# Pairing the query halves of one key block in the attention steps of a fused layer, with a second query buffer

**Profile.** One profiled execution on the slowest core, in us unless ns is written; L12 is line 12 of the kernel. 1 busy time (PEld: TensorE's weight loads), 2 busy tenths in 40 slices (PEclk: granted clock), 3 DMA queues, 4 the chain that ended last, 5 costly groups with the idle time before them and its releaser, 6 DMA issues.

```text
span 347.4 us, 13369 instructions
## 1 busy us (share of the span) xinstructions
PE 328.3 (95%) x5363; PEld 171.8 (49%) x5363; DVE 236.7 (68%) x655; ACT 298.9 (86%) x530; POOL 218.4 (63%) x260
## 2 busy tenths in 40 slices
PE   5988999999999999999999999999998999999995
PEld 5567433322322355555665555555554656543333
DVE  7998769685088528983499538983598637990483
ACT  1867797899899999999999989999898989998980
POOL 8446900776773166977888787878776697972000
PEclk9999999999999999999999999999999999999999
DMA  7386899941356636766585946765676645232222
GB/s 172 75 269 142 278 182 268 278 135 54 90 152 162 114 88 168 145 172 109 137 155 104 220 100 157 144 168 105 143 153 148 128 97 136 54 52 61 74 62 60
DMA packets 75930, 47.86 MB, mean 138 GB/s; under 512 B 31206, under 2 KB 70310, under 8 KB 75851
## 3 DMA queue, kind: packets, MB, share of 16 engines
q1 hardware_dynamic: 68315, 41.65, 47.3%
q0 software_dynamic: 6640, 4.69, 10.1%
q10 hardware_dynamic: 912, 0.66, 1.0%
HBM read 34.15 MB, written 13.02 MB: 136 GB/s over the span
## 4 chain that ended last, share of the span: by engine, by line
PE 39%; DVE 16%; DMA 14%; ACT 13%; POOL 9%; issue 6%; SPq 1%; ACTq 0%; POOLq 0%; DVEq 0%
PE ps L1404 14%; PE ps L1326 14%; DMA sum_dram<-ytok,meta 13%; ACT probs L801 12%; PE ps L1350 5%; DVE ps L976 4%; POOL sum_dram L663 4%; PE ps L1364 2%; POOL gated L681 2%; POOL gated L679 2%; PE ps L1228 2%; DVE xn_row L864 2%; POOL hid L686 2%; DVE probs L921 1%; PE ps L1383 1%
## 5 line engine op out<-in xcount | busy, mean ns | idle before, releaser
L801 ACT ACTIVATE probs<-ps 128x512 f32<-128x512 f32 x384 | 201.9, 609 | 18.9 <-DVE ps L976 14.1
L1404 PE MATMUL ps<-q_aug,k_aug 128*32 128x512 bf16 x2048 | 160.9, 381 | 5.7 <-issue 0.9
L1326 PE MATMUL ps<-probs,v_aug 128*32 128x512 f32 x1024 | 132.8, 592 | 0.7 <-ACT probs L801 0.7
L1404 PEld LDWEIGHTS ps<-q_aug,k_aug 128*32 128x32 bf16 x2048 | 53.0, 95 | 117.3 <-ACT probs L801 75.7
L976 DVE SCALAR_TENSOR_TENSOR ps<-ps,ndelta,toep 128x256 f32<-128x256 f32 (+2 forms) x160 | 74.4, 513 | 38.8 <-PE ps L1404 37.7
L663 POOL DMA_INDIRECT sum_dram<-ytok,meta x39 | 61.9, 1587 | 34.5 <-DMA sum_dram<-ytok,meta 26.8
L976 DVE SCALAR_TENSOR_TENSOR ps<-ps,toep 128x384 f32<-128x384 f32 (+2 forms) x160 | 64.4, 449 | 20.8 <-PE ps L1404 20.3
L805 ACT ACTIVATE probs<-ps 128x1024 f32<-128x1024 f32 x64 | 63.5, 1029 | 8.4 <-PE ps L1404 8.4
L679 POOL TENSOR_TENSOR gated<-room,gv_sb 128x256 f32<-128x256 f32 x39 | 47.2, 1211 | 7.8 <-ACT room L809 7.8
L651 POOL DMA_INDIRECT xslot_dram<-xn_row,slot x32 | 31.1, 972 | 26.1 <-DVE wtop L963 16.9
L1326 PEld LDWEIGHTS ps<-probs,v_aug 128*32 128x32 f32 x1024 | 32.9, 110 | 20.4 <-ACT probs L801 1.6
(11 more groups left out here) (140 smaller groups left out, 216.4 us busy)
## 6 DMA issues: line engine op xcount, KB each, us to landing
w_ring<-in_w_t SPq DMA_DIRECT2D x39, 256.0 KB, 2.9
w_ring<-in_w_t SPq DMA_DIRECT2D x39, 128.0 KB, 3.0
q_aug<-parts_dram SPq DMA_DIRECT2D x144, 32.0 KB
k_aug<-parts_dram SPq DMA_DIRECT2D x48, 96.0 KB
toep<-ext_dram SPq DMA_DIRECT2D x4, 768.0 KB, 6.7
parts_dram<-room SPq DMA_DIRECT2D x8, 384.0 KB, 3.7
xslot_dram<-free_row SPq DMA_DIRECT2D x1, 2535.0 KB, 16.7
room<-xslot_dram SPq DMA_DIRECT2D x36, 64.0 KB
```

The costliest lines, as they stand in the source:

```text
L801: act.activation(p[:, j2 * CHUNK:(j2 + 1) * CHUNK], ps[:, 2 * (h % 2) + j2, :], ACT.Exp, scale=QSCALE).then_inc(probs_ready, 1)
L1326: last = mm(ps[32 * h:32 * h + VROW, PV_BANKS[c], :], v_aug[:, b * BLOCKS + j, at:at + VROW], probs[:, (g % 2) * HG + h, j2 * CHUNK:(j2 + ...
L1404: last = mm(ps[strip:strip + 32, 2 * (h % 2) + j2, :], k_aug[:, h, j * P + strip:j * P + strip + 32], q_aug[:, h, c * CHUNK:(c + 1) * CHUN ...
```

**Starting point.**

| what | us |
|---|---|
| median of 3 runs (lowest, highest) | 348.97 (348.02, 349.4) |
| the profiled execution's own time | 349.18 |
| its span | 347.4 |
| PE busy | 328.3 |
| ScalarE busy | 298.9 |
| VectorE busy | 236.7 |
| GpSimd busy | 218.4 |

**Computes.**

```python
xn = layernorm(x)
# attention: q, k, v of 16 heads
scores = einsum('bihd,bjhd->bhij', q, k) / sqrt(8)
rel = clip(i - j + 128, 0, 256)          # beyond 128 positions the bias is constant
attn = softmax(scores + rel_bias[rel])
a = einsum('bhij,bjhd->bihd', attn, v).reshape(B, S, D) @ W_out + b_out
# experts
topv, topi = top_k(xn @ Wg.T, 2); w = softmax(topv)
h = silu(xn @ W1[e].T + b1[e]) * (xn @ W2[e].T + b2[e])
y = sum over the two experts e of w[e] * (h @ W3[e].T + b3[e])
out = x + a + y
```

**Change tried.** Iterations 1 to 6 take one key block against both query halves in a step, where before it was two key blocks against one half; iterations 0 and 7 keep the old pairing. In every step the near banks are made first (the smaller first), and the exponentials read the far bank first. With the new pairing, steps 0, 1, 2, 5, 6 and 7 of an iteration have one near bank of two per head, and steps 3 and 4 have two; no step of iterations 1 to 6 has none, so line 805's double instruction is used in iterations 0 and 7 only. The queries get a second buffer, loaded a whole iteration ahead. The score matmuls contract over 81 rows instead of 128, and VectorE's two memsets of the unused rows at the start are gone. The expert tiles run in steps 16 to 56 without 29 and 45. The scatter is spread over steps 5 to 12 (before, 5 to 13) and its second half starts per eight tiles; the routing weights are made earlier; the widening of the tile marks (hot_cols) moves from the slot computation to step 10; GpSimd multiplies the two gate halves before it waits for the tanh.

```diff
+TILE_STEPS = [s for s in range(16, 57) if s not in (29, 45)]
+KROWS = FAR_B_ROW + PARTS
-SCATTER = {(0, 5): (0, range(0, 6)), (0, 6): (0, range(6, 9)), (0, 7): (0, range(9, 12)), (1, 0): (0, range(12, 16)),
-           (1, 1): (1, range(0, 3)), (1, 2): (1, range(3, 6)), (1, 3): (1, range(6, 9)), (1, 4): (1, range(9, 12)),
-           (1, 5): (1, range(12, 16))}
+SCATTER = {5: [(0, 0, 8), (0, 8, 9)], 6: [(0, 9, 12)], 7: [(0, 12, 15)], 8: [(0, 15, 16), (1, 0, 3)], 9: [(1, 3, 5)],
+           10: [(1, 5, 8), (1, 8, 9)], 11: [(1, 9, 12)], 12: [(1, 12, 16)]}
+def units(s):
+    it, g = s // GROUPS, s % GROUPS
+    if 0 < it < ITERS - 1:
+        return [(0, g), (1, g)]
+    return [(g // PAIRS, 2 * (g % PAIRS)), (g // PAIRS, 2 * (g % PAIRS) + 1)]
+def near_in(s):
+    return [max(0, hi - lo) for lo, hi in (near_blocks(c, j) for c, j in units(s))]
+def near_order(s):
+    sizes = near_in(s)
+    return [x for x in sorted(range(2), key=lambda x: sizes[x]) if sizes[x]]
+def scores_order(s):
+    near = near_order(s)
+    return near + [x for x in range(2) if x not in near]
+def exp_order(s):
+    near = near_order(s)
+    return [x for x in range(2) if x not in near] + near
...
-        q_aug = sb("q_aug", [P, HG, SEQ], BF16)
+        q_aug = sb("q_aug", [P, 2, HG, SEQ], BF16)
...
+            def load_next_q(it):
+                b, hg, buf = it // NHG, it % NHG, it % 2
...
+                if g == 0:
+                    if it > 0:
+                        sp.wait_ge(scores_ready, s * 2 * HG)
+                    else:
+                        load_far(1, rows_next)
+                    load_next_q(it + 1)
...
-                if isinstance(m, int) and m == -2:
-                    sp.wait_ge(scattered, 16 * TOPK * TILES)
+                if it * GROUPS + g == TILE_STEPS[0] - 2:
+                    for done, n in zip(scattered, (BLOCKS, BLOCKS, TILES)):
+                        sp.wait_ge(done, 16 * n)
                     load_tokens(0)
...
-            for ring in (k_aug, q_aug):
-                dve.memset(ring[64:P].rearrange("p h t -> p (h t)").bitcast(F32), 0.0).then_inc(ring_clear, 1)
...
                 for h in range(HG):
-                    for j2 in range(2):
-                        if not (first == 2 and h < 2):
-                            pe.wait_ge(probs_ready, it * BANKS + (g * HG + h) * 2 + j2 - 3)
-                        j = 2 * jp + j2
+                    for x in scores_order(s):
+                        if h >= 2:
+                            pe.wait_ge(probs_ready, exp_count(s, h - 2, x))
+                        elif s > 0:
+                            pe.wait_ge(probs_ready, exp_count(s - 1, h + 2, x))
+                        c, j = units(s)[x]
                         for strip in range(0, P, 32):
-                            last = mm(ps[strip:strip + 32, 2 * (h % 2) + j2, :], k_aug[:, h, j * P + strip:j * P + strip + 32],
-                                      q_aug[:, h, c * CHUNK:(c + 1) * CHUNK], start=True, stop=True, tile_position=(0, strip))
+                            last = mm(ps[strip:strip + 32, 2 * (h % 2) + x, :], k_aug[0:KROWS, h, j * P + strip:j * P + strip + 32],
+                                      q_aug[0:KROWS, it % 2, h, c * CHUNK:(c + 1) * CHUNK], start=True, stop=True, tile_position=(0, strip))
```

More of the change, by code:

```diff
@@ L102 @@
 assert GROUPS % RING == 0 and HALVES == 2
-assert MOE_FIRST + ETILES + DRAIN < ITERS * GROUPS - PAIRS
+assert len(TILE_STEPS) == ETILES and TILE_STEPS[-1] + DRAIN < ITERS * GROUPS - PAIRS - 1
 def far_is_delta(j, c):
@@ L119, in near_parts, with near_blocks, scores_count, exp_count @@
     return out
[L122 to L133, removed]
-NEAR_GROUPS = [g for g in range(GROUPS) if near_parts(g // PAIRS, g % PAIRS)]
[L137 to L149, removed]
+NEAR_GROUPS = [g for g in range(GROUPS) if near_parts(g // PAIRS, g % PAIRS)]
+def units(s):
[3 more added lines that the diff above has]
+    return [(g // PAIRS, 2 * (g % PAIRS)), (g // PAIRS, 2 * (g % PAIRS) + 1)]
+def near_blocks(c, j):
+    return max(j - 1, 4 * c), min(j + 2, 4 * c + 4)
+def near_in(s):
[9 more added lines that the diff above has]
+    return [x for x in range(2) if x not in near] + near
+def scores_count(s, h, x):
+    return (s * HG + h) * 2 + scores_order(s).index(x) + 1
+def exp_count(s, h, x):
+    return (s * HG + h) * 2 + exp_order(s).index(x) + 1
+def near_count(s, h, x):
+    return sum(len(near_order(s2)) for s2 in range(s)) * HG + h * len(near_order(s)) + near_order(s).index(x) + 1
+def last_group(it, c):
+    for s in range(it * GROUPS, (it + 1) * GROUPS):
+        if (c, BLOCKS - 1) in units(s):
+            return s, units(s).index((c, BLOCKS - 1))
+SAVE_STEP = {(it, c): last_group(it, c)[0] + (1 if last_group(it, c)[1] == 0 else 2) for it in range(ITERS) for c in range(HALVES)}
+def tile_of(it, g, lag=0):
+    s = it * GROUPS + g - lag
+    return TILE_STEPS.index(s) if s in TILE_STEPS else None
 def layer_kernel(nc, x, w_qkv, b_qk, b_v, w_out, b_out, consts, rel_t, wg_t, w12_t, w3_t, b123, out):
@@ L319, in layer_kernel @@
         hot_ready, b12_ready, b12_saved = sem("hot_ready"), sem("b12_ready"), sem("b12_saved")
-        zeros_ready, slots_clear, scattered = sem("zeros_ready"), sem("slots_clear"), sem("scattered")
+        zeros_ready, slots_clear = sem("zeros_ready"), sem("slots_clear")
+        scattered = [sem(f"scattered{i}") for i in range(3)]
         gen_toep_loaded, gen_reloaded = sem("gen_toep_loaded"), sem("gen_reloaded")
@@ L328, in layer_kernel @@
         q_loaded = [sem(f"q_loaded{i}") for i in range(HALVES)]
+        q_next = [sem(f"q_next{i}") for i in range(2)]
         v_placed = sem("v_placed")
@@ L333, in layer_kernel @@
         tok_loaded = [sem(f"tok_loaded{i}") for i in range(2)]
-        w3_loaded = [sem(f"w3_loaded{i}") for i in range(RING)]
+        w3_loaded = [sem(f"w3_loaded{i}") for i in range(W3S)]
         w12_loaded = [sem(f"w12_loaded{i}") for i in range(RING)]
@@ L475, in next_rows @@
             def next_rows(it, g):
[L477 to L485, removed]
+                s = it * GROUPS + g
+                if g == 0:
[4 more added lines that the diff above has]
+                    load_next_q(it + 1)
+                for half in range(HALVES):
+                    if g == max(s2 % GROUPS for s2 in range(it * GROUPS, (it + 1) * GROUPS) if any(j // PAIRS == half for c, j in units(s2))):
+                        sp.wait_ge(scores_ready, (s + 1) * 2 * HG)
+                        load_k(it + 1, half)
             def load_tokens(n):
@@ L641, in _, with scatter @@
             pool.wait_ge(ids_ready, 1)
[L643 to L650, removed]
+            def scatter(k, t0, t1):
+                if k == 1 and t0 % BLOCKS == 0:
+                    cols = slice(t0, t0 + BLOCKS)
+                    pool.wait_ge(scattered[t0 // BLOCKS], 16 * BLOCKS)
+                    pool.tensor_copy(xn_row[:, cols, D + 1], wtop[:, cols, 1]).then_inc(weights_ready, 1)
+                    pool.wait_ge(weights_ready, 2 + t0 // BLOCKS)
+                for t in range(t0, t1):
                     pool.indirect_dma_start(out=xslot_dram, out_offset=bass.IndirectOffsetOnAxis(ap=slot[:, k, t:t + 1], axis=0),
-                                            in_=xn_row[:, t, :], in_offset=None).then_inc(scattered, 16)
+                                            in_=xn_row[:, t, :], in_offset=None).then_inc(scattered[2 if k else t // BLOCKS], 16)
             def sum_tile(m):
@@ L677, in hidden @@
                 first, second = gv_sb[:, r, 0:DFF], gv_sb[:, r, DFF:GV]
+                pool.wait_ge(gv_saved, m + 1)
+                pool.tensor_tensor(gated[:, r, :], first, second, ALU.mult).then_inc(hid_chain, 1)
                 pool.wait_ge(tanh_ready, m + 1)
-                pool.tensor_tensor(gated[:, r, :], tanh_g[:, r, :], first, ALU.mult).then_inc(hid_chain, 1)
                 pool.wait_ge(hid_chain, 2 * m + 1)
-                pool.tensor_tensor(gated[:, r, :], gated[:, r, :], first, ALU.add).then_inc(hid_chain, 1)
+                pool.tensor_tensor(tanh_g[:, r, :], tanh_g[:, r, :], gated[:, r, :], ALU.mult).then_inc(hid_chain, 1)
@@ L692, in step @@
[L692 to L698, removed]
+                m, out_m = tile_of(it, g), tile_of(it, g, DRAIN)
+                if out_m is not None:
+                    sum_tile(out_m)
+                for saved, at in SAVE_STEP.items():
+                    if at + 1 == it * GROUPS + g:
+                        normalise(*saved)
@@ L699, in step @@
+                for part in SCATTER.get(it * GROUPS + g, []):
+                    scatter(*part)
+                if (it, g) == (2, GROUPS - 3):
                     for n in range(HALVES, NCH):
                         add_value_bias(n)
-                if going(m, 0):
-                    hidden(m, g)
+                if m is not None:
+                    hidden(m)
             for s in range(ITERS * GROUPS):
@@ L783, in _, with step @@
```

(128 more changed lines are left out.)

171 lines of the change are left out of this document (89 added, 82 removed).

**Forecast.** PE was taken to bound the expert stage (steps 18 to 56) and ScalarE the steps outside it; 0.8 + 1.5 + 0.9 + 0.8 - 0.7 = 3.3 us off 349.0 gave 345.7 us, range 342.5 to 349.0.

**After the run.** Run time went up by 1.9%.

The changed kernel took 357.11 us (median of 4 runs, 354.56 to 360.14) against 348.5 us before (347.33 to 349.4); the ratio is 1.0189, with a 95% interval of 1.0133 to 1.0245. It is slower. The profiled execution was the longest of the four (360.14 us, with a span of 358.3 us and the lowest mean granted clock, 0.986 against 0.990 to 1.000), so its trace shows more than the median loss. All ratios in this text are of undisturbed runs only, so they can differ from the quotient of two medians.

What follows compares the result with a forecast made beforehand.

Steps and rivals of the forecast that it cites:

- the first: Expert stage, steps 18 to 56: PE bounds it and its work is unchanged, so almost nothing, perhaps 0.5 to 1 us gained.
- Waits of ScalarE in iteration 1: Mostly iteration 1: reading the far bank first hides 0.20 to 0.28 us waits for the bias add, about 1.5 us together.
- the double exponentials: ScalarE's steps outside the expert stage: losing the doubles costs about nothing, since eight single exponentials take 4.03 us.
- The memsets: Start, ahead of the statistics: two memsets of 1.76 us go, the input's arrival takes back part, 0.8 us gained.
- The widening of the tile marks: hot_cols widening, 1.45 us in the chain, moves to a slacker step: 0.9 us gained.
- The scatter: Before step 16: scatter wanted two steps sooner, its end plus the load of the rows falls close, 0.7 us of stall.
- 81 rows: Score matmuls: nothing expected from contracting over 81 rows, since the number of columns streamed is the same.
- The rival that the prediction named: Near-bank-first makes PE wait 0.1 us in 39 saturated steps, 3.9 us; late scatter adds 2: about 351.5 us; slower 0.09.

**Why the prediction was wrong.**

The prediction was 345.7 us, faster; measured were 357.11 us, 1.9% slower. The step that failed is the first, on the stage that takes 200 of the 347 us: that the expert stage is bounded by TensorE alone, whose work the change leaves as it is, so that "almost nothing" would happen there, or 0.5 to 1 us be gained.

**The main cause.** TensorE's second expert matmul takes its input from GpSimd, and GpSimd issues, in the same order of instructions, accumulating DMAs that each wait for the landing of the one before. A landing took 3.9 us in the median before the change and 4.1 us after it, at most 5.9 and 7.0 us. In 7 of 39 tiles GpSimd handed its product over just in time even before the change (TensorE waited 1.7 us for it in all); after it TensorE waited 8.4 us, and its granted clock was 0.84 in the mean in two stretches of 11 us with a long wait. In the expert stage TensorE was idle 5.8 us more and busy 3.5 us longer. The same waits stand in shorter executions of other variants of the change: 6.5 us in a span of 354.2 us with the queries loaded in three parts, 5.8 us in 353.0 us with the DMA behind the products, 4.5 us in 349.8 us with the value bias back. What shows that this is the cause: with the sums sent to two tensors in turn, so that GpSimd's waits for landings fall from 35.2 us to none, the changed kernel took 0.9966 of the time before (0.9935 to 0.9996) and the kernel before, with the same edit, 0.9967 (0.9936 to 0.9998). The 1.9% of loss is gone, and of the 8.4 us of waits ahead of the second expert matmul 0.2 us are left. Whether the DMAs also land sooner when they go to two tensors, the traces do not show. Nor is the forecast gain of 3.3 us there without the chain: the shortest of ten runs of each took 345.93 us with the change and 345.85 us without it.

**A busy TensorE is not the only bound.** TensorE was busy 25.00 of 25.00 us in windows of the kernel before, and that was read as "nothing else is near". GpSimd was busy some 20.1 to 20.6 us of the same 25 and spent 26.8 us of the trace waiting for landings. TensorE's step took 4.9 us: (307.5 - 116.4) / 39, with step 18's start at 116.4 us taken as 107.8 plus two steps of 4.3 us. In the chain the next DMA started about 0.7 us after the landing of the one before. In the kernel before, the first of these two took 5.1 us to land (until 158.6 us):

```profile
153.48 1.58 POOL L663 DMA_INDIRECT sum_dram<-ytok,meta  x1 [1.10 <-DMA sum_dram<-ytok,meta]
...
159.31 1.60 POOL L663 DMA_INDIRECT sum_dram<-ytok,meta  x1 [1.87 <-DMA sum_dram<-ytok,meta]
```

With the median landing the chain's own step is thus 3.9 + 0.7 = 4.6 us, close to TensorE's 4.9, and a landing over 4.2 us makes it longer than that; 17 of 38 DMAs waited for a landing. GpSimd stood so close behind that it waited for ScalarE's tanh in 4 of 39 tiles only, where with two tensors for the sums it did in 35. The prediction named this chain only for a small gain, from two steps without a tile in which it could catch up. The chain of waits of the kernel before had shown more, as 13% of it was the landing of these DMAs:

```profile
PE ps L1404 14%; PE ps L1326 14%; DMA sum_dram<-ytok,meta 13%; ACT probs L801 12%; PE ps L1350 5%; DVE ps L976 4%; POOL sum_dram L663 4%; PE ps L1364 2%; POOL gated L681 2%; POOL gated L679 2%; PE ps L1228 2%; DVE xn_row L864 2%; POOL hid L686 2%; DVE probs L921 1%; PE ps L1383 1%
```

The Trainium skill, "DMA: Bandwidth & Descriptors", section "Anatomy of one DMA — SWDGE (gpsimd) path", gives about 2 us as the fixed part of a DMA that GpSimd issues, most of it the receipt of the write. The trace does not agree for these accumulating DMAs: the least was 3.2 us, and the measured time is what counts here. The Trainium skill, "DMA: Bandwidth & Descriptors", section "Rules for kernel authors", says that an accumulating DMA beside another access of the same bytes has to wait for the earlier one's semaphore, so the chain can't simply be dropped; no run here shows what happens without the wait.

**What in the change filled GpSimd's last room.** Eight value-bias products (3.78 us) moved from step 15, ahead of the first tile, to step 21, among the tiles. Neither the list of changes nor the prediction has this move. With it alone undone the kernel took 352.72 us, a ratio of 1.007 (1.0007 to 1.0133) instead of 1.0189 (1.0133 to 1.0245), so it probably takes part; but made alone on the kernel before it cost nothing measurable (1.0025, 0.9979 to 1.0071), and with two tensors for the sums it can stay where it is. The new pairing also ends both halves of an iteration in neighbouring steps, with a normalising product of about 1.0 us in each; with the old pairing put back alone the ratio was 1.0113 (1.0039 to 1.0187), and with pairing and bias both put back 1.0173 (1.0049 to 1.0296). These intervals are too wide to give the pairing a share. Loading the queries in three parts instead of one burst gave nothing (1.0194). What besides the bias makes the chain worse after the change is open.

**Waits of ScalarE in iteration 1 (1.5 us expected from reading the far bank first, nothing lost with the double exponentials).** Nothing came: from step 7 to step 15 it was 38.2 us, against 38.3 before. ScalarE's waits in that stretch did shrink, from 1.9 us (six of 0.2 to 0.5 us) to 1.35 us (0.79 + 0.28 + 0.28), but the lost doubles took back what that gave. This is ScalarE's timeline in the changed kernel, four double exponentials in a row in iteration 0, then four steps of singles:

```profile
55.61 3.77 ACT L864 ACTIVATE probs<-ps 128x1024 f32<-128x1024 f32 x4 [0.19 <-PE ps L1479]
...
70.79 16.35 ACT L860 ACTIVATE probs<-ps 128x512 f32<-128x512 f32 x32
```

Four doubles take 3.77 us, eight singles 16.35 / 4 = 4.09 us, 0.3 us more for the same elements in each of the two steps of an iteration that had doubles. The prediction had a time for eight singles (4.03 us) and none for the doubles.

**The memsets (0.8 us).** Right in kind, too large: they were gone, but the statistics then waited for the input until 4.79 us, where they had started at 5.18 us behind the memsets. Their last instruction (the aggregate) ended at 7.28 us instead of 7.50 us, 0.2 us earlier. In the changed kernel's profiled execution the clock then fell between 24 and 28 us (0.50 and 0.66 in its two halves), so that the first scores came at 36.78 us against 35.44 us before. That fall is not the change's: the kernel before with the two sums had it too and its first scores at 37.07 us, the changed kernel with them did not and had its first scores at 35.29 us.

**The widening of the tile marks, moved to a slacker step (0.9 us expected).** Nothing came of it: from the first scores to the start of step 7 it was 69.47 - 35.44 = 34.03 us before and 70.79 - 36.78 = 34.01 us after.

**The scatter, wanted two steps sooner (0.7 us of stall expected).** The stall did not happen. The last scatter was issued at 99.0 us, against 102.7 us before; ScalarE ran 40 exponentials without a wait up to the first tile's tanh at 113.05 us, and TensorE did not wait ahead of the first expert matmul of a tile (0.0 us in all).

**81 rows and the order of banks.** As forecast, 81 contraction rows instead of 128 did not shorten the score matmuls: the median score matmul took 379 ns in both kernels. The rival that the prediction named, that TensorE waits for the later exponential, would have needed 3.9 us; TensorE's waits for single exponentials ahead of the score matmuls went from 0.7 to 4.0 us in all. Yet the changed kernel with two tensors for the sums has the same 4.0 us and is no slower than before, so these did not set the time. The time that this rival gave, 351.5 us, was still short of the measured one.

**What to carry to other kernels.**

- Where one engine is busy all the time, look at the others' slack per period too. An engine whose in-order stream holds waits for DMA landings has a period of its own (here 4.6 us per tile at the median landing, against TensorE's step of 4.9 us), and a landing that takes longer, or work put between two hand-overs, can hold up the busy engine.
- A product that the bottleneck needs should not stand in order behind a wait for a landing. Swapping the two in a loop did not help here (1.0203); a looser wait, with a second target, did.
- In a diff that moves much at once, list every instruction that changes its step, on the quiet engines too: the eight products that were overlooked here put a wait of 1.6 us on TensorE.

**What the runs showed of the hardware.**

- The landing of the same DMA, 39 times in one execution, took 3.2 to 5.9 us before the change and 3.2 to 7.0 us after it. The changed kernel's four runs lay between 354.56 and 360.14 us, ten runs with two chains between 345.93 and 348.34 us; that the landings make this scatter is likely and not shown.
- A long idle time on TensorE can cost twice. After a wait of 3.0 us eight value matmuls took 2.00 us instead of 1.07, and the granted clock was 0.84 in the mean over 11 us, a mix of the levels of 1.2 and 2.4 GHz. The same came behind a wait of 2.31 us in this trace and, with the queries in three parts, behind waits of 3.29 and 2.64 us. Behind waits of 1.57 and 1.32 us in the changed kernel's trace the clock stayed at 1.00. The Trainium skill, "TensorE: Matmul & The Clock Gate", section "What's actually happening", says that a throttled clock is the default and that activity releases it; the trace agrees as to the fall behind these longer waits.
- One 128x1024 exponential in a row of such takes about 0.92 us ((3.77 - 1.02) / 3, with 1.02 us for one alone), two 128x512 ones 1.02 us (16.35 / 16).
- A fall of the clock at the start comes in some executions of a kernel and not in others. With two sums, the runs with a mean granted clock of 0.999 or 1.000 took 345.85 to 346.60 us (ten of them, both kernels), and those with 0.994 or 0.995 took 346.86 to 348.34 us (also ten). One of each kind was traced: the second had the clock at 0.50 between 24 and 26 us. So differences of 1 or 2 us between medians of few runs say little here.
